# Three norms of a decoder layer moved into its feed-forward loop, one tile a unit, and two additions reordered on VectorE

## The chip, the cores and the metric

The kernel runs on one core of one Trainium2 chip. The metric is device time in microseconds (us): the median of the runs of the whole program. The engines are named as the profile names them: PE (TensorE, matmuls) and PEld (its weight loads), DVE (VectorE), ACT (ScalarE), POOL (GpSimd), and SP, which here only issues DMAs.

## What is computed

One decoder layer on 32 x 64 tokens of width 512, in three residual steps, each behind a layer norm:

```python
def _layernorm(x, axis=-1, eps=1e-05):
    m = jnp.mean(x, axis=axis, keepdims=True)
    v = jnp.var(x, axis=axis, keepdims=True)
    return (x - m) / jnp.sqrt(v + eps)
...
    x = x + _L0_attn_ref(_layernorm(x, axis=-1))
    x = x + _L0_xattn_ref(_layernorm(x, axis=-1), ctx_4096, mask_BxSxS2_bk0, fside_Bx32xSxS2_0, L0_xattn_Wq, L0_xattn_Wk, L0_xattn_Wv, L0_xattn_Wo)
    x = x + _L0_ffn_ref(_layernorm(x, axis=-1), L0_ffn_gate_qweight, ...)
```

The first step is an autocorrelation, the second cross attention with 32 heads of width 128, the third a gated feed-forward block (`gate * sigmoid(gate) * up`, then `@ Wd`) of inner width 1376 with 4-bit weights. The change concerns the end of the second step and the third.

## The kernel before

Three phases follow each other, each a block of its own with one hand-written instruction list for each engine; at the end of a block all engines meet before the next begins. Order is thus the order in which each engine's list is written, and semaphores join the lists. The 2048 tokens stand as 16 tiles of 128 tokens in `x1`, four tiles to a chunk, four chunks (0 to 3). Operands of matmuls are split into a high and a low f16 part, and a product is three matmuls (`PASSES`); "hi" below is the f16 copy that ACT makes, "lo" the f16 rest (f32 minus hi).

**Attention** (`attention_phase`) loops over 16 pairs of heads (`i`) and 4 chunks (`c`). In step (i, c) PE projects for the next step, and does the heads and the output product of this one. The output of a tile of tokens goes to `out_ps`, which has two slots: PE may write tile t only when DVE has added tile t - 2 to `x1` (`add_rows`, line 1052). DVE makes the lo parts of all projections (line 1004) and of the heads (line 1045), and the softmax (`softmax_top`, `softmax_end`, `prob_lo`; lines 1011 to 1039). SP turns the probabilities by DMA (line 745). Step (15, 2), `last_turn`, is the last that prepares another step: there `score` stands ahead of `project(2)` on PE, and on DVE the whole softmax and the lo of `v` stand ahead of the additions of the four output tiles.

**Norms ahead of the feed-forward block.** A chunk's norm (`RowNorm`) takes four `bn_stats` (`statistics`, line 1151), `bn_aggr` and a small chain of 128x4 operations for the reciprocal root (`aggregate`, `root`; lines 1163 to 1165 and 106 to 112), four `tensor_scalar` that make the normed rows (`normalise`, line 1181), all on DVE; one hi copy of 128x2048 on ACT (line 1188), one lo subtraction of 128x2048 on POOL (line 1192), and eight DMA transposes on SP into `xT` (line 1201). Chunks 0 and 1 are done in attention steps (15, 1) and (15, 2), and SP ends its list with a wait until chunk 1 is turned. Chunks 2 and 3 are done within the feed-forward loop.

**Feed-forward** (`ffn_phase`) loops over 44 units n = 11 c + j (chunk c, slice j of 128 inner columns). A unit is on PE eight groups of two matmuls (lines 1376; `ORDER` gives which of gate and up, and `group_ps` has four banks) and, between them, the 12 matmuls of the down product of unit n - 2 (line 1391). ACT scales out groups 0, 1, 4 (line 1420); DVE adds groups 2, 3 and 5, 6, 7 to them (line 1473). Then a chain over three engines makes the inner value: POOL `gate` (line 1517), ACT `sigmoid` (1426), POOL `silu` (1522), DVE `product` (1479), ACT `inner_hi` (1432), POOL `inner_lo` (1526), and PE's down product takes it. DVE's list in unit n is: group 2, product of n - 1, groups 3 and 5, what there is of a norm, the addition of a finished tile (`add_down`, line 1483), groups 6 and 7. POOL's is: `inner_lo` of n - 1, `gate`, `silu`, and at one unit the lo of a whole chunk. With `STARTS = (0, NT + 6)`, chunk 2 has its statistics in units 0 to 3, `aggregate` and the root in 4 to 6, `normalise` in 7 and 8, hi and lo in 9; chunk 3 the same from unit 17 on. PE needs chunk c turned at unit 11 c.

Of the kernel before, what the change touches and what calls it, by code (L numbers as in the profile page):

```python
# [13 lines left out]
ALU = mybir.AluOpType  # L14
# [626 lines left out]
def attention_phase(g):  # L641
# [7 lines left out]
    with ExitStack() as ctx:  # L649
# [31 lines left out]

        norms = [RowNorm(g, c + 1, c * TT, TT, norm_small, norm_xn, norm_xs[c]) for c in range(NCH - 2)]

# [28 lines left out]
        def norm_of(i, c):  # L712

            return norms[c - 1] if i == NP - 1 and 0 < c < NCH - 1 else None

# [15 lines left out]
        def _(sp):  # L731
# [26 lines left out]
            def step(i, c, more):  # L758
                if c < NCH - 2 or more and not (isinstance(i, int) and i == NP - 1):
                    sp.wait_ge(s_biased, NCH * i + c + 2)  # L760
                    load_bias(i if c < NCH - 2 else i + 1, (c + 2) % NCH)
                turn_probs(i, c)
                if i == NP - 1 and c > 1:
                    norms[c - 2].turn(sp)
# [23 lines left out]
            pairs(sp, step_and_unpack, lambda: tail.turn(sp))  # L788
            norms[1].wait_turned(sp)

# [202 lines left out]
        def _(dve):  # L993
# [81 lines left out]
            def step(i, c, more):  # L1075
# [22 lines left out]
                if more and last_turn(i, c):  # L1098
                    softmax_top(*after(i, c))
                    softmax_end(*after(i, c))  # L1100
                    prob_lo(*after(i, c))
                    proj_lo(2, *after(i, c))
                    add_rows(i, c, (0, 1))
                    dve.wait_ge(g.n_lo, norm.index)
                    norm.normalise(dve)
                    add_rows(i, c, (2, 3))
                    return
# [174 lines left out]
def ffn_phase(g):  # L1282
# [13 lines left out]
    with ExitStack() as ctx:  # L1296
# [3 lines left out]
        def sem(name):  # L1300
# [15 lines left out]
        down_ps = ctx.enter_context(nc.psum_tensor("down_ps", [P, TT, D], F32))  # L1316
        norms = [RowNorm(g, c + 1, c * TT, TT, norm_small, norm_xn, norm_xs) for c in (NCH - 2, NCH - 1)]
        STARTS = (0, NT + 6)

        s_group, s_act_out, s_dve_out = sem("f_group"), sem("f_act_out"), sem("f_dve_out")  # L1320
        s_gate, s_sig, s_silu, s_inn, s_inn_hi, s_inn_lo = (
            sem(f"f_{x}") for x in ("gate", "sig", "silu", "inn", "inn_hi", "inn_lo"))
        s_down, s_half, s_sum = (sem(f"f_{x}") for x in ("down", "half", "sum"))
        s_store, s_wd = g.s_store, g.s_wd
# [25 lines left out]
        def _(sp):  # L1350
            sp.wait_ge(g.s_d_kept, 16 * NT)
            for j in range(NT):
                sp.dma_start(wd[:, j, :, :], g.wd_kept[j]).then_inc(s_wd, 16)  # L1353
            norms[0].turn(sp)
            outv = d["out"].rearrange("b s d -> (b s) d").rearrange("(t p) d -> p t d", p=P)
            for t in range(NCH * TT):
                if t == TT:
                    norms[1].turn(sp)
                sp.wait_ge(s_sum, t + 1)
                sp.dma_start(outv[:, t:t + 1, :], x1[:, t:t + 1, :]).then_inc(s_store, 16)  # L1360
# [54 lines left out]
        def _(act):  # L1415
# [12 lines left out]
            def inner_hi(n):  # L1428
# [3 lines left out]
                act.activation(inner[:, n % RING, 0, :], inn[:, n % 2, :], ACT.Copy).then_inc(s_inn_hi, 1)  # L1432

            def half_out(tile):
                c, t = divmod(tile, TT)
# [6 lines left out]
            for n in range(UNITS):  # L1442
# [6 lines left out]
                if n > 0:  # L1449
                    inner_hi(n - 1)  # L1450
                for norm, start in zip(norms, STARTS):
                    if n == start + 9:
                        act.wait_ge(g.n_turned[norm.index - 1], 16 * 2 * TT)
                        norm.hi(act)
                if c > 0 and j == 0:
# [10 lines left out]
        def _(dve):  # L1466
            def group_out(n, b):
# [3 lines left out]
                else:  # L1471
                    dve.wait_ge(s_dve_out, 5 * n + DVE_GROUPS.index(b))
                dve.scalar_tensor_tensor(held(n, b), group_tile(b), scale(n, b), held(n, b),  # L1473
                                         ALU.mult, ALU.add).then_inc(s_dve_out, 1)

            def product(n):
                dve.wait_ge(s_silu, n + 1)
# [7 lines left out]
            for n in range(UNITS):  # L1485
# [4 lines left out]
                group_out(n, 5)  # L1490
                for norm, start in zip(norms, STARTS):
                    m = n - start
                    if 0 <= m < TT:
                        norm.statistics(dve, (m,))
                    if m == TT:
                        norm.aggregate(dve)
                    if TT <= m < TT + RSQRT_PARTS:
                        norm.root(dve, (m - TT,))
                    if m == 7:
                        dve.wait_ge(g.n_lo, norm.index)  # L1500
                        if norm.index == NCH - 1:
                            dve.wait_ge(g.n_turned[1], 16 * 2 * TT)
                    if m in (7, 8):
                        norm.normalise(dve, (2 * m - 14, 2 * m - 13))
                if added_in(n) is not None:
# [8 lines left out]
        def _(pool):  # L1514
# [9 lines left out]
            def inner_lo(n):  # L1524
                pool.wait_ge(s_inn_hi, n + 1)
                pool.tensor_tensor(inner[:, n % RING, 1, :], inn[:, n % 2, :], inner[:, n % RING, 0, :],  # L1526
                                   ALU.subtract).then_inc(s_inn_lo, 1)

            for n in range(UNITS):
                if n > 0:  # L1530
                    inner_lo(n - 1)
                gate(n)
                silu(n)
                for norm, start in zip(norms, STARTS):
                    if n == start + 9:
                        norm.lo(pool)
            inner_lo(UNITS - 1)
# [69 lines left out]
```

## Time and profile before

| | us |
|---|---|
| median of 3 runs (range) | 1999.65 (1996.74 to 2004.07) |
| the profiled execution, its own time | 2005.52 |
| its span, first to last instruction | 2003.7 |
| PE busy in the span | 1904.2 |
| attention's last matmul to the first of the feed-forward block | 1704.66 to 1706.75 |
| first start of unit 43, the last | 1985.73 |

A timeline row reads: start, duration, engine, line, operation, what it writes <- what it reads, count; in brackets the idle time ahead of it on its engine and what ended it. Several instructions of one kind in a row are merged.

### The profile page before, as it was taken

What the parts mean: (1) busy time and instruction counts of PE and PEld (TensorE: products, weight loads), DVE (VectorE), ACT (ScalarE), POOL (GpSimd) and SP (SyncE); (2) the same over time, 40 slices, a digit from 0 to 9 for tenths busy, and PEclk for the clock granted to TensorE, in tenths of its full rate; (3) what the DMA queues carried; (4) which work ended last, traced back from release to release, by engine and by line L of the source; (5) the groups of instructions that cost most, each with busy time, mean ns of one, the idle gap of its engine ahead of it and who ended that gap; (6) DMA issues with size and microseconds to landing.
All of it is one profiled execution on the core that took longest, in us unless ns stands there. A gap on an engine that the chain in (4) does not pass through costs nothing. (4 is left out here: it accounts for less than half of the span.)

```text
span 2003.7 us, 37756 instructions
## 1 busy us (share of the span) xinstructions
PE 1904.2 (95%) x16112; PEld 1063.6 (53%) x16112; DVE 1341.8 (67%) x2439; ACT 707.6 (35%) x1155; POOL 361.2 (18%) x254
## 2 busy tenths in 40 slices
PE   3888799999999999999999999999999998899998
PEld 2655455565555555556555565555655554334343
DVE  4888556666666676666666666765666657788876
ACT  3666223333232323233232323232332322454454
POOL 1343200000000001000010000010000001466665
PEclk8999899999999999999999999999999999999999
DMA  6444421222212121322212121312212112110100
GB/s 178 87 95 78 102 67 40 75 64 53 73 43 73 39 78 39 91 67 49 73 44 78 39 73 41 76 34 63 64 22 69 27 22 48 64 27 17 43 11 33
DMA packets 260105, 118.27 MB, mean 59 GB/s; under 512 B 214368, under 2 KB 245856, under 8 KB 259680
## 3 DMA queue, kind: packets, MB, share of 16 engines
q1 hardware_dynamic: 258240, 111.65, 22.5%
q10 hardware_dynamic: 1696, 4.19, 0.6%
q8 instruction: 127, 2.08, 0.4%
q14 instruction: 42, 0.34, 0.1%
HBM read 75.16 MB, written 7.08 MB: 41 GB/s over the span
## 5 line engine op out<-in xcount | busy, mean ns | idle before, releaser
L94 PE MATMUL out_ps<-wo_split,headsT 128*128 128x512 f16 x1536 | 353.6, 382 | 5.4 <-DVE x L1052 3.3
L94 PE MATMUL proj_ps<-cT,wk_split 128*128 128x512 f16 x1536 | 345.2, 382 | 5.8 <-DVE qT L1004 5.8
L94 PE MATMUL proj_ps<-xT,wq_split 128*128 128x512 f16 x1536 | 343.3, 380 | 3.7 <-DVE wq_split L996 3.7
L94 PE MATMUL proj_ps<-wv_split,cT 128*128 128x256 f16 x3072 | 346.5, 273 | 0.0
L94 PEld LDWEIGHTS proj_ps<-wv_split,cT 128*128 128x128 f16 x3072 | 295.5, 98 | 36.7
L810 POOL TENSOR_TENSOR bias<-bias,mask 128x512 f32<-128x512 f32 x64 | 85.8, 1342 | 1045.3 <-DMA bias<-in_fside_Bx32xSxS 1045.3
L94 PEld LDWEIGHTS proj_ps<-cT,wk_split 128*128 128x128 f16 x1536 | 150.8, 98 | 190.2 <-issue 6.9
L94 PEld LDWEIGHTS proj_ps<-xT,wq_split 128*128 128x128 f16 x1536 | 150.4, 98 | 186.1 <-DVE wq_split L996 4.2
L94 PEld LDWEIGHTS out_ps<-wo_split,headsT 128*128 128x128 f16 x1536 | 140.5, 98 | 189.4 <-DVE x L1052 44.8
L1004 DVE SCALAR_TENSOR_TENSOR kT<-proj_ps,kT 128x512 f16<-128x512 f32 x128 | 88.5, 691 | 197.4 <-ACT kT L930 197.4
L1376 PE MATMUL group_ps<-xT,gu_int 128*128 128x512 f16 x704 | 185.2, 383 | 15.2 <-DVE part L1473 12.2
L1004 DVE SCALAR_TENSOR_TENSOR v<-proj_ps,v 128x512 f16<-128x512 f32 x128 | 88.4, 692 | 166.1 <-ACT v L930 166.1
L1473 DVE SCALAR_TENSOR_TENSOR part<-group_ps,gu_scale,part 128x512 f32<-128x512 f32 x220 | 159.9, 746 | 59.3 <-PE group_ps L1376 26.2
L1052 DVE SCALAR_TENSOR_TENSOR x<-out_ps,x 128x512 f32<-128x512 f32 x256 | 169.3, 681 | 6.5 <-PE out_ps L94 6.5
L1004 DVE SCALAR_TENSOR_TENSOR qT<-proj_ps,qT 128x512 f16<-128x512 f32 x128 | 88.2, 690 | 125.9 <-ACT qT L930 125.8
L930 ACT ACTIVATE kT<-proj_ps 128x512 f16<-128x512 f32 x128 | 76.4, 597 | 244.4 <-PE proj_ps L94 244.4
L930 ACT ACTIVATE v<-proj_ps 128x512 f16<-128x512 f32 x128 | 76.3, 597 | 221.2 <-PE proj_ps L94 221.2
L1391 PE MATMUL down_ps<-wd_split,inner 128*128 128x512 f16 x528 | 143.0, 382 | 4.3 <-POOL inner L1526 2.5
L94 PE MATMUL high<-rowsT,room 128*128 128x256 f16 x768 | 93.2, 285 | 46.1 <-DMA rowsT<-xs 33.6
L930 ACT ACTIVATE qT<-proj_ps 128x512 f16<-128x512 f32 x128 | 76.3, 597 | 170.7 <-PE proj_ps L94 170.4
L1376 PEld LDWEIGHTS group_ps<-xT,gu_int 128*128 128x128 f16 x704 | 66.1, 98 | 108.6 <-DVE part L1473 27.3
L936 ACT ACTIVATE exps<-scores 128x512 f32<-128x512 f32 x64 | 40.4, 631 | 210.0 <-DVE scores L1021 210.0
(126 smaller groups left out, 1998.1 us busy)
## 6 DMA issues: line engine op xcount, KB each, us to landing
bias<-in_fside_Bx32xSxS SPq DMA_DIRECT2D x64, 256.0 KB, 2.9
room<-in_L_xattn_Wq SPq DMA_DIRECT2D x16, 512.0 KB, 4.0
room<-in_L_xattn_Wk SPq DMA_DIRECT2D x16, 512.0 KB, 5.0
room<-in_L_xattn_Wv SPq DMA_DIRECT2D x16, 512.0 KB, 6.0
room<-in_L_xattn_Wo SPq DMA_DIRECT2D x16, 512.0 KB, 6.7
gu_raw<-in_gu_q SPq DMA_DIRECT2D x11, 512.0 KB, 4.5
out<-x SPq DMA_DIRECT2D x16, 256.0 KB, 2.0
x<-in_x ACTq DMA_DIRECT2D x1, 3072.0 KB, 18.5
```

Source lines behind the costliest of these rows:

```text
L94: mm = eng.matmul(out, lhs(a, k), rhs(b, k), start=(first and n == 0 and m == 0), stop=(last and n == end and m == len(PASSES) - 1))
L810: pool.tensor_tensor(rows, rows, mask[:, c * NG:(c + 1) * NG, :], ALU.add).then_inc(s_biasmask, 1)
L930: act.activation(proj_target(w, c, h, 0), proj_ps[:, h, :], ACT.Copy, scale=proj_scale(w)).then_inc(s_proj_hi, 1)
L936: act.activation(e[:, :, :], s[:, :, :], ACT.Exp).then_inc(s_exp, 1)
L1004: dve.scalar_tensor_tensor(proj_target(w, c, h, 1), proj_ps[:, h, :], proj_scale(w), proj_target(w, c, h, 0), ALU.mult, ALU.subtract).then ...
L1052: dve.scalar_tensor_tensor(rows, out_ps[:, t % 2, :], 2.0 ** -(SH_V + SH_W), rows, ALU.mult, ALU.add).then_inc(s_added, 1)
L1376: mm = pe.matmul(group_ps[:, at % BANKS, :], g.gu_int[:, j, b, :], xT[:, a, b % KT, c * CH:(c + 1) * CH], start=(a == 0), stop=(a == 1))
L1391: mm = pe.matmul(down_ps[:, t, :], inner[:, n % RING, a, t * P:(t + 1) * P], wd[:, j, b, :], start=(j == 0 and m == 0), stop=(j == NT - 1 ...
L1473: dve.scalar_tensor_tensor(held(n, b), group_tile(b), scale(n, b), held(n, b), ALU.mult, ALU.add).then_inc(s_dve_out, 1)
```

## The change

Chunk 1's norm leaves attention step (15, 2); chunks 1, 2 and 3 are now all normed in the feed-forward loop, from units 0, 10 and 20 on, each in nine units: two tiles of statistics in each of the first two, the aggregate and the root in the next three, then one tile in each of four. A tile is no longer normed on DVE: ACT does it in one `Identity` with a scale and a bias for each row, then copies it to hi; POOL subtracts for lo; SP turns hi and lo of that tile. DVE adds one 128x4 operation, `norm_offset`, for the bias. In step (15, 2) DVE's additions of tiles 0 and 1 go ahead of and behind `prob_lo`.

```diff
-        norms = [RowNorm(g, c + 1, c * TT, TT, norm_small, norm_xn, norm_xs[c]) for c in range(NCH - 2)]
+        norms = [RowNorm(g, c + 1, c * TT, TT, norm_small, norm_xn, norm_xs[c]) for c in range(1)]
...
-            norms[1].wait_turned(sp)
...
                     softmax_end(*after(i, c))
+                    add_rows(i, c, (0,))
                     prob_lo(*after(i, c))
+                    add_rows(i, c, (1,))
                     proj_lo(2, *after(i, c))
-                    add_rows(i, c, (0, 1))
-                    dve.wait_ge(g.n_lo, norm.index)
-                    norm.normalise(dve)
                     add_rows(i, c, (2, 3))
...
-        STARTS = (0, NT + 6)
+        norms = [RowNorm(g, c + 1, c * TT, TT, norm_small, norm_xn, norm_xs) for c in range(1, NCH)]
+        norm_offset = sb("norm3_offset", [P, TT])
+        STARTS = (0, NT - 1, 2 * NT - 2)
...
+            def turn_norm(k):
+                norm = norms[k]
+                for t in range(TT):
+                    at = (norm.tile + t) * P
+                    for a in range(2):
+                        sp.wait_ge((s_norm_hi, s_norm_lo)[a], TT * k + t + 1)
+                        sp.dma_start_transpose(xT[:, a, :, at:at + P], norm_xs[:, a, t, :]
+                                               ).then_inc(g.n_turned[norm.index], 16)
...
-                if t == TT:
-                    norms[1].turn(sp)
+                if t in (TT, 2 * TT):
+                    turn_norm(t // TT)
...
+            def norm_tile(k, t):
+                norm = norms[k]
+                act.wait_ge(s_norm_scaled, k + 1)
+                if k > 0:
+                    act.wait_ge(s_norm_lo, TT * (k - 1) + t + 1)
+                if t == 0:
+                    act.wait_ge(g.n_turned[norm.index - 1], 16 * 2 * TT)
+                act.activation(norm_xn[:, t, :], norm.rows(t), ACT.Identity, bias=norm_offset[:, t:t + 1],
+                               scale=norm.rstd[:, t:t + 1]).then_inc(s_norm_xn, 1)
+                act.wait_ge(s_norm_xn, TT * k + t + 1)
+                act.activation(norm_xs[:, 0, t, :], norm_xn[:, t, :], ACT.Copy).then_inc(s_norm_hi, 1)
...
-                for norm, start in zip(norms, STARTS):
-                    if n == start + 9:
-                        act.wait_ge(g.n_turned[norm.index - 1], 16 * 2 * TT)
-                        norm.hi(act)
+                for k, start in enumerate(STARTS):
+                    if 0 <= n - start - 5 < TT:
+                        norm_tile(k, n - start - 5)
...
+            def norm_step(k, m):
+                norm = norms[k]
+                if m < 2:
+                    norm.statistics(dve, (2 * m, 2 * m + 1))
+                if m == 2:
+                    if k > 0:
+                        dve.wait_ge(s_norm_xn, TT * k)
+                    norm.aggregate(dve)
+                if m >= 2:
+                    norm.root(dve, (m - 2,))
+                if m == 4:
+                    dve.scalar_tensor_tensor(norm_offset[:, :], norm.mv[:, :, 0], -1.0, norm.rstd[:, :],
+                                             ALU.mult, ALU.mult).then_inc(s_norm_scaled, 1)
...
+            def norm_lo(k, t):
+                pool.wait_ge(s_norm_hi, TT * k + t + 1)
+                pool.tensor_tensor(norm_xs[:, 1, t, :], norm_xn[:, t, :], norm_xs[:, 0, t, :],
+                                   ALU.subtract).then_inc(s_norm_lo, 1)
...
-                    if n == start + 9:
-                        norm.lo(pool)
+                for k, start in enumerate(STARTS):
+                    if 0 <= n - start - 5 < TT:
+                        norm_lo(k, n - start - 5)
```

The first place is the end of attention step (15, 2) on DVE, from the last operations of the softmax on, as it stood before:

```order
L1032 RECIPROCAL row<-row 128x8
L1034 TENSOR_TENSOR exps<-exps,row 128x512
L1039 TENSOR_TENSOR probs<-exps,probs 128x512
L1004 SCALAR_TENSOR_TENSOR v<-proj_ps,v 128x512 x2
L1052 SCALAR_TENSOR_TENSOR x<-out_ps,x 128x512 x2
L1181 TENSOR_SCALAR norm_xn<-x,norm_mean_var,norm_rstd 128x512 x4
L1052 SCALAR_TENSOR_TENSOR x<-out_ps,x 128x512 x2
L1045 SCALAR_TENSOR_TENSOR headsT<-oT_ps,headsT 128x8x64 x2
```

and as it stands now (line numbers are those of the changed kernel, one or two lower here):

```order
L1031 RECIPROCAL row<-row 128x8
L1033 TENSOR_TENSOR exps<-exps,row 128x512
L1051 SCALAR_TENSOR_TENSOR x<-out_ps,x 128x512
L1038 TENSOR_TENSOR probs<-exps,probs 128x512
L1051 SCALAR_TENSOR_TENSOR x<-out_ps,x 128x512
L1003 SCALAR_TENSOR_TENSOR v<-proj_ps,v 128x512 x2
L1051 SCALAR_TENSOR_TENSOR x<-out_ps,x 128x512 x2
L1044 SCALAR_TENSOR_TENSOR headsT<-oT_ps,headsT 128x8x64 x2
```

The four normalising operations are gone, and the first two additions stand around `prob_lo` instead of behind `v`. Ahead of this piece, between the lo of `kT` and that of `headsT`, the statistics, the aggregate and the root chain (4 + 4 + 13 instructions) are gone too.

The second place is POOL in the feed-forward loop around a norm's lo, before (chunk 2, unit 9; L1517 is `gate`, L1522 `silu`, L1526 `inner_lo`):

```order
L1526 TENSOR_TENSOR inner<-inn,inner 128x512
L1517 TENSOR_TENSOR part<-part 128x512
L1522 TENSOR_TENSOR inn<-inn,part 128x512
L1192 TENSOR_TENSOR room<-room 128x2048
L1526 TENSOR_TENSOR inner<-inn,inner 128x512
```

and now (chunk 1, units 5 and 6; L1544, L1549, L1553 are the same three operations, L1558 is `norm_lo`):

```order
L1553 TENSOR_TENSOR inner<-inn,inner 128x512
L1544 TENSOR_TENSOR part<-part 128x512
L1549 TENSOR_TENSOR inn<-inn,part 128x512
L1558 TENSOR_TENSOR room<-room 128x512
L1553 TENSOR_TENSOR inner<-inn,inner 128x512
L1544 TENSOR_TENSOR part<-part 128x512
L1549 TENSOR_TENSOR inn<-inn,part 128x512
L1558 TENSOR_TENSOR room<-room 128x512
```

One pass of 2048 elements behind a `silu` has become four of 512, behind the `silu` of four units, for three chunks instead of two.

The third place is ACT in the same units, now (L1431 scales groups out, L1443 is `inner_hi`, L1437 `sigmoid`; before, L1188 stood between the last two in unit 9 alone):

```order
L1431 ACTIVATE part<-group_ps,gu_scale 128x512 x3
L1443 ACTIVATE inner<-inn 128x512
L1453 ACTIVATE room<-x,norm_offset,norm_rstd 128x512
L1456 ACTIVATE room<-room 128x512
L1437 ACTIVATE inn<-part 128x512
```

The two operations of a tile stand between `inner_hi` and `sigmoid` of each of the four units.

## Rows read from the trace of the kernel before

**Rows 1.** Timeline of attention's last two steps: PE, DVE, ACT and SP's queue.
```profile
1677.62 1.09 ACT L946 ACTIVATE headsT<-oT_ps 128x512 f16<-128x512 f32 x2 [0.23 <-PE oT_ps L94]
...
1678.16 0.95 PE L94 MATMUL score_ps<-kT,qT 128*64 128x64 f16 x48 [0.60 <-DVE kT L1004]
...
1681.02 1.29 DVE L1045 SCALAR_TENSOR_TENSOR headsT<-oT_ps,headsT 128x512 f16<-128x512 f32 x2
1682.22 0.68 DVE L1011 SCALAR_TENSOR_TENSOR scores<-score_ps,bias 128x512 f32<-128x512 f32 x1
...
1684.30 2.75 PE L94 MATMUL out_ps<-wo_split,headsT 128*128 128x512 f16 x12
...
1687.80 0.69 DVE L1039 TENSOR_TENSOR probs<-exps,probs 128x512 f16<-128x512 f32 x1 [0.70 <-ACT probs L941]
1687.84 2.50 SPq L745 DMA_TRANSPOSE probsT<-probs  x2
1688.41 1.28 DVE L1004 SCALAR_TENSOR_TENSOR v<-proj_ps,v 128x512 f16<-128x512 f32 x2
...
1690.35 4.32 PE L94 MATMUL out_ps<-wo_split,headsT 128*128 128x512 f16 x12 [3.29 <-DVE x L1052]
...
1694.60 0.95 PE L94 MATMUL oT_ps<-probsT,v 64*128 64x64 f16 x48
1694.68 10.38 SPq L1201 DMA_TRANSPOSE xT<-room  x8
...
1697.63 7.03 PE L94 MATMUL out_ps<-wo_split,headsT 128*128 128x512 f16 x24 [2.08 <-ACT headsT L946]
...
1704.69 0.69 DVE L1052 SCALAR_TENSOR_TENSOR x<-out_ps,x 128x512 f32<-128x512 f32 x1 [0.60 <-PE out_ps L94]
```

**Rows 2.** Timeline of PE in the feed-forward loop: starts of units 4 to 8, 12, 21 and 29.
```profile
1728.88 1.03 PE L1376 MATMUL group_ps<-xT,gu_int 128*128 128x512 f16 x4
...
1734.93 1.03 PE L1376 MATMUL group_ps<-xT,gu_int 128*128 128x512 f16 x4
...
1744.99 1.03 PE L1376 MATMUL group_ps<-xT,gu_int 128*128 128x512 f16 x4
...
1751.03 1.03 PE L1376 MATMUL group_ps<-xT,gu_int 128*128 128x512 f16 x4
...
1757.83 1.03 PE L1376 MATMUL group_ps<-xT,gu_int 128*128 128x512 f16 x4
...
1785.50 1.03 PE L1376 MATMUL group_ps<-xT,gu_int 128*128 128x512 f16 x4
...
1841.17 1.03 PE L1376 MATMUL group_ps<-xT,gu_int 128*128 128x512 f16 x4
...
1900.47 1.03 PE L1376 MATMUL group_ps<-xT,gu_int 128*128 128x512 f16 x4
```

**Rows 3.** Timeline of POOL and DVE in the loop: the chain, and POOL's long pass.
```profile
1733.12 1.16 POOL L1526 TENSOR_TENSOR inner<-inn,inner 128x512 f16<-128x512 f32 x1 [1.64 <-ACT inner L1432]
...
1773.29 4.07 POOL L1192 TENSOR_TENSOR room<-room 128x2048 f16<-128x2048 f32 x1
...
1773.92 3.99 DVE L1479 TENSOR_TENSOR inn<-inn,part 128x512 f32<-128x512 f32 x1
...
1826.40 0.69 DVE L1479 TENSOR_TENSOR inn<-inn,part 128x512 f32<-128x512 f32 x1
...
1832.27 0.69 DVE L1479 TENSOR_TENSOR inn<-inn,part 128x512 f32<-128x512 f32 x1
```

**Rows 4.** Timeline of ACT and PE in the loop: units 2, 3 and 5.
```profile
1717.66 0.81 PE L1391 MATMUL down_ps<-wd_split,inner 128*128 128x512 f16 x3 [1.74 <-DMA wd_split<-wd_kept]
...
1729.49 0.63 ACT L1426 ACTIVATE inn<-part 128x512 f32<-128x512 f32 x1 [2.50 <-POOL part L1517]
...
1740.06 1.49 PE L1391 MATMUL down_ps<-wd_split,inner 128*128 128x512 f16 x3
```

**Rows 5.** Groups by line with shapes kept apart, whole span: ACT's `Identity`.
```profile
L397 ACT ACTIVATE xn<-x,mix_offset,mix_rstd 128x512 f32<-128x512 f32 x30 | 22.7, 804 | 12.0 <-DVE mix_offset L517 12.0
```

More of the change, by code:

```diff
@@ L712, in norm_of @@
         def norm_of(i, c):
-            return norms[c - 1] if i == NP - 1 and 0 < c < NCH - 1 else None
+            return norms[0] if i == NP - 1 and c == 1 else None
         def unpacked_at(i, c):
@@ L762, in step @@
                 turn_probs(i, c)
-                if i == NP - 1 and c > 1:
-                    norms[c - 2].turn(sp)
+                if i == NP - 1 and c == 2:
+                    norms[0].turn(sp)
                 if c == 0 and not (isinstance(i, int) and i == NP - 1):
@@ L1316, in ffn_phase @@
         down_ps = ctx.enter_context(nc.psum_tensor("down_ps", [P, TT, D], F32))
-        norms = [RowNorm(g, c + 1, c * TT, TT, norm_small, norm_xn, norm_xs) for c in (NCH - 2, NCH - 1)]
-        STARTS = (0, NT + 6)
+        norms = [RowNorm(g, c + 1, c * TT, TT, norm_small, norm_xn, norm_xs) for c in range(1, NCH)]
+        norm_offset = sb("norm3_offset", [P, TT])
+        STARTS = (0, NT - 1, 2 * NT - 2)
         s_group, s_act_out, s_dve_out = sem("f_group"), sem("f_act_out"), sem("f_dve_out")
@@ L1322, in ffn_phase @@
             sem(f"f_{x}") for x in ("gate", "sig", "silu", "inn", "inn_hi", "inn_lo"))
+        s_norm_scaled, s_norm_xn, s_norm_hi, s_norm_lo = (
+            sem(f"f_norm_{x}") for x in ("scaled", "xn", "hi", "lo"))
         s_down, s_half, s_sum = (sem(f"f_{x}") for x in ("down", "half", "sum"))
@@ L1353, in _ @@
                 sp.dma_start(wd[:, j, :, :], g.wd_kept[j]).then_inc(s_wd, 16)
-            norms[0].turn(sp)
+            def turn_norm(k):
[6 more added lines that the diff above has]
+                                               ).then_inc(g.n_turned[norm.index], 16)
+            turn_norm(0)
             outv = d["out"].rearrange("b s d -> (b s) d").rearrange("(t p) d -> p t d", p=P)
             for t in range(NCH * TT):
-                if t == TT:
-                    norms[1].turn(sp)
+                if t in (TT, 2 * TT):
+                    turn_norm(t // TT)
                 sp.wait_ge(s_sum, t + 1)
@@ L1490, in _ @@
                 group_out(n, 5)
[L1491 to L1504, printed above, removed]
+                for k, start in enumerate(STARTS):
+                    if 0 <= n - start < 5:
+                        norm_step(k, n - start)
                 if added_in(n) is not None:
@@ L1533, in _ @@
                 silu(n)
-                for norm, start in zip(norms, STARTS):
-                    if n == start + 9:
-                        norm.lo(pool)
+                for k, start in enumerate(STARTS):
+                    if 0 <= n - start - 5 < TT:
+                        norm_lo(k, n - start - 5)
             inner_lo(UNITS - 1)
```

## The prediction

> **What bounds the kernel now.** PE is busy for 1904.2 of the span's 2003.7 us (the table above), so what matters is where PE waits. The page's slices show the dips; I then read the timeline at the two places that the change touches.
>
> The first is attention's end [rows 1]. The scores end at 1678.16 + 0.95 = 1679.11, but DVE takes them only at 1682.22: it is still in chunk 1's root chain, and then does the heads' lo (1681.02). PE's output product starts at 1684.30 and stops after two tiles, at 1687.05, because DVE's additions stand behind `prob_lo` and `v`. PE goes on at 1690.35, after 3.29 us without work, and at half rate: 4.32 us for 12 matmuls that took 2.75 before, then 7.03 for 24. That is the lower of TensorE's two clock levels, 1.2 instead of 2.4 GHz. Last, SP's list ends with chunk 1's eight transposes, until 1694.68 + 10.38 = 1705.06, next to DVE's last addition (1704.69 + 0.69 = 1705.38).
>
> The second is the feed-forward loop. An undisturbed unit takes 1734.93 - 1728.88 = 6.05 us of PE [rows 2], 0.216 for each of its 28 matmuls. The eight units in which chunk 2's norm is felt (4 to 11) take 1785.50 - 1728.88 = 56.6 us, 8.2 more than 8 x 6.05; chunk 3's (21 to 28) 59.3, 10.9 more, with additions of chunk 1's tiles in it; the nine between them 55.7, 1.2 more, for chunk 0's finished tiles. The largest single loss is unit 5, in which PE feels DVE's aggregate and first root part (groups 6 and 7 come late): 10.06 us, 4.0 too many.
>
> **Attention's end, changed.** Without statistics and root, DVE's lo of the heads (1.29) follows ACT's hi (two, from 1677.62 to 1678.71) and ends about 1679.5; the scores are taken then, 2.7 us earlier. From there to `prob_lo` it was 1687.80 - 1682.22 = 5.58 us [rows 1], so `prob_lo` could start at 1685.1. But the first addition now stands ahead of it and needs an output tile: PE's product starts at 1684.30 as before, behind its own projection, so tile 0 is out at 1685.7 (half of 2.75), added by 1686.3, `prob_lo` is done at 1687.0, and tile 1 (out at 1687.05) is added by 1687.7. PE finds both slots free in time and runs all 24 matmuls through, until 1687.05 + 12 x 0.216 = 1689.65; before, it was 1690.35 + 4.32 = 1694.67. `v` is done at 1687.7 + 1.28 = 1689.0. The transposes of the probabilities took 2.50 for the pair, from 1687.84 to 1690.34, 1.85 after `prob_lo`; now that is 1688.9. So the heads start at 1689.65, 4.95 us before 1694.60. From them to the last output product it stays 1697.63 - 1694.60 = 3.03 us; that product takes 24 x 0.216 and its end, 5.3, at the full clock, where it took 7.03. Sum: **-6.7**. If the 2.08 us ahead of that product leave PE on the lower level, 7.03 stands and the sum is -4.95. SP's wait for the transposes is gone; kept, it would hold the block's end.
>
> **The loop: what is costed at nothing.** Chunk 1's statistics put two more tiles on DVE in units 0 and 1 together, 2 x 0.69; PE waits 1.74 us for the down weights there [rows 4]. Without that cover they cost up to 1.4. ACT's tile (`Identity`, 0.80 [rows 5], and a copy of 0.63 like `sigmoid`'s pass) fits into the 2.50 us in which ACT waits for `gate` ahead of `sigmoid` [rows 4]; if it didn't, the whole chain behind it would be late. SP issues as many transposes a chunk as before. They wait behind the store of a finished tile (chunk 2's behind that of unit 16, chunk 3's behind that of unit 27), and hold later stores, for which nobody waits; the last tile's lo stands in units 8, 18 and 28, and PE needs the chunks at 11, 22 and 33.
>
> **What costs.** The aggregate with the first root part comes three times: 3 x 4.0 = 12.0. The last root part cost 1757.83 - 1751.03 - 6.05 = 0.75 in unit 7 [rows 2]; with `norm_offset` I take 1.0, and 1.5 in the two chunks where an addition stands behind it in the same unit: 4.0. The middle root part was free (unit 6, 6.04), but has an addition beside it in chunk 2 (0.7), and ACT's copies of finished tiles in chunk 3 (0.5).
>
> The tile units are new. Product, `inner_hi`, `inner_lo`, `gate`, `sigmoid`, `silu` and the next product are one ring over three engines, nearly as long as a unit: where it runs freely, products start 1832.27 - 1826.40 = 5.87 us apart [rows 3], against 6.05 on PE. `norm_lo` starts when `silu` ends, just when the product wants to. With POOL's long pass in that place the product took 3.99 us instead of 0.69, and ended at 1777.91, 0.55 after POOL's pass (1777.36) [rows 3]. A pass of 512 elements of these types takes 1.16 (`inner_lo`), so the product ends some 1.67 after `silu` instead of 0.72: the ring grows by 0.95, to 6.82, and falls back 0.78 a unit. PE bears 1.5 of that: `inner_lo` ends at 1733.12 + 1.16 = 1734.28, and the down product that takes it follows four matmuls into unit 5, at 1734.93 + 0.86 = 1735.79. So four tile units cost 4 x 0.78 - 1.5 = 1.6. Where additions stand in the same units (two in chunk 2, three in chunk 3) there is less room, and I take 2.6 and 2.9. The ring makes good only 0.18 a unit, so the double statistics of chunks 2 and 3, two units later, meet it still late: 0.65 each, between 0 and 1.4.
>
> One rule bears on the 0.95. The Trainium skill, "SBUF — State Buffer", section "Who interferes with whom", says that a VectorE instruction with two SBUF inputs and a GpSimd one that reads SBUF exclude each other: the second to issue waits until the first has finished. By that the product would need its full 0.69 behind POOL, and the twelve tile units would cost about 1.7 more in all (12 x 0.14); the row's 0.55 decides here.
>
> Together 12.0 + 4.0 + 1.2 + 1.6 + 2.6 + 2.9 + 1.3 = 25.6, where the same stretches cost 8.2 + 10.9 + 1.2 = 20.3. The loop loses **5.3**. Its bounds: -5 (tile units and statistics free, root parts 0.75 each) and +13 (each tile unit 0.95, root parts 2, statistics 1.4).
>
> **Sum.** -6.7 + 5.3 = -1.4 us, on a span of 2003.7 in an execution of 2005.52. That is 5.9 above the median of the runs, 1999.65; against the median I predict **1998.3**. A measurement of this kernel can tell about 0.5%, 10 us, from no change; the forecast is thus no change: attention's end gains, and the loop gives most of it back.
>
> **Rivals.** (1) The product gets ahead of `norm_lo`. If DVE issues first, `norm_lo` waits, in POOL's idle time of 1.64 us ahead of `inner_lo` [rows 3], and the tile units and late statistics cost nearly nothing: 1.6 + 2.6 + 2.9 + 1.3 = 8.4 less, **1990**. For it: both wait for the same `silu`, and would start within a few hundredths of each other. Against it: behind `silu` the long pass began at 1773.29 and the product at 1773.92. The Trainium skill, "SBUF — State Buffer", section "Who interferes with whom", also has the order of issue decide which of the two is blocked. Chance 0.15.
> (2) The half rate spreads, and the kernel is slower. In unit 5, behind DVE's late groups, three matmuls took 1.49 instead of 0.81 [rows 4], and I put such a stretch at 2 us, half of that unit's 4.0. If the waits of the root parts and the tile units bring on six more, they cost 12, and attention's last product at 7.03 costs 1.7: 1998.3 + 13.7 = **2012**. It decides where the waits of one unit add up to what unit 5 had. Against it: behind the wait of 1.74 in unit 2 three matmuls took 0.81 [rows 4]. 0.10.
> (3) Attention's end gains less, because the addition that now stands ahead of `prob_lo` holds it, the transposes and so the heads longer than I have it: then some 3 of the 6.7 come, and the time is **2002**. Against it: `prob_lo` is still done 1.5 us earlier than at 1688.49. 0.12.
> The forecast has 0.58, its own range 1993 to 2005; 0.05 is left over.
>
> **How the numbers follow.** The range, 1988 to 2008, holds the forecast, (3) and most of (1), and leaves out (2). Faster by over 0.5% (below 1989.7): half of (1) and a little of the rest, 0.10. Slower by over 0.5% (above 2009.6): most of (2), 0.08. Within: 0.82.
>
> **What would show it.** Right: the last 24 output matmuls in 5.3 us and attention's end 6 to 7 us earlier; three units of about 10 us (3, 13, 23); products of about 1.6 us in twelve units, and PE losing some 0.8 us in the later ones of each four. Wrong: products of 0.69 in the tile units (1); matmuls at half rate in many units (2); PE idle for 2 us or more between the second and third output tile of step (15, 2), or ahead of the heads (3); or ACT late at `sigmoid`, with the tile's copy ahead of it.

## The result and the profile after

The changed kernel takes 1995.6 us in the median of 13 runs (1990.52 to 1998.67), the kernel before, beside it, 2003.72 in 13 runs (1996.74 to 2005.93). The ratio is 0.996, its 95% interval 0.9951 to 0.9969: 8 us, less than the 0.5% taken as the bound of no change, but clear of zero. The forecast was a gain of 1.4 us. The profiled execution took 1995.6, with a span of 1993.5.

The end of attention in the timeline of the changed kernel (start, duration, engine, line, operation; in brackets the idle time ahead and what ended it):

```profile
1678.48 0.95 PE L94 MATMUL score_ps<-kT,qT 128*64 128x64 f16 x48 [0.60 <-DVE kT L1003]
1678.57 1.29 DVE L1044 SCALAR_TENSOR_TENSOR headsT<-oT_ps,headsT 128x512 f16<-128x512 f32 x2
1679.77 0.68 DVE L1010 SCALAR_TENSOR_TENSOR scores<-score_ps,bias 128x512 f32<-128x512 f32 x1
...
1684.62 5.34 PE L94 MATMUL out_ps<-wo_split,headsT 128*128 128x512 f16 x24
...
1686.12 0.69 DVE L1051 SCALAR_TENSOR_TENSOR x<-out_ps,x 128x512 f32<-128x512 f32 x1 [1.46 <-PE out_ps L94]
1686.73 0.68 DVE L1038 TENSOR_TENSOR probs<-exps,probs 128x512 f16<-128x512 f32 x1
...
1689.90 0.88 PE L94 MATMUL oT_ps<-probsT,v 64*128 64x64 f16 x48
...
1692.85 5.34 PE L94 MATMUL out_ps<-wo_split,headsT 128*128 128x512 f16 x24 [2.07 <-ACT headsT L945]
...
1698.23 0.69 DVE L1051 SCALAR_TENSOR_TENSOR x<-out_ps,x 128x512 f32<-128x512 f32 x1 [0.60 <-PE out_ps L94]
...
1699.24 1.02 PE L1387 MATMUL group_ps<-xT,gu_int 128*128 128x512 f16 x4 [1.05 <-PEq L649]
```

Against [rows 1]: the heads' lo comes 0.1 us behind the scores instead of 2.9; the 24 output matmuls run through in 5.34 where they stopped for 3.29, and so do the last 24. From the start of the scores to the end of the last addition it is 1698.92 - 1678.48 = 20.44 us, where it was 1705.38 - 1678.16 = 27.22. The loop starts 0.32 behind that addition; before, 1.37.

The loop, in the same timeline: PE in units 3 and 13, which feel DVE's aggregate and first root part of units 2 and 12, and DVE and POOL around them.

```profile
1714.91 1.26 POOL L1544 TENSOR_TENSOR part<-part 128x512 f32<-128x512 f32 x1
1714.94 1.25 DVE L1163 TENSOR_SCALAR norm_var<-norm_mean_var 128x4 f32<-128x4 f32 x1
...
1716.91 1.27 POOL L1549 TENSOR_TENSOR inn<-inn,part 128x512 f32<-128x512 f32 x1 [0.74 <-ACT inn L1437]
1717.03 1.17 DVE L110 SCALAR_TENSOR_TENSOR norm_rstd<-norm_guess,norm_rstd 128x4 f32<-128x4 f32 x1
...
1719.04 0.60 PE L1387 MATMUL group_ps<-xT,gu_int 128*128 128x512 f16 x2 [1.77 <-DVE part L1496]
...
1720.35 0.81 PE L1402 MATMUL down_ps<-wd_split,inner 128*128 128x512 f16 x3
...
1745.95 1.15 POOL L1558 TENSOR_TENSOR room<-room 128x512 f16<-128x512 f32 x1
1746.02 1.63 DVE L1517 TENSOR_TENSOR inn<-inn,part 128x512 f32<-128x512 f32 x1
...
1752.83 1.63 DVE L1517 TENSOR_TENSOR inn<-inn,part 128x512 f32<-128x512 f32 x1
...
1780.72 0.17 DVE L1163 TENSOR_SCALAR norm_var<-norm_mean_var 128x4 f32<-128x4 f32 x1
...
1780.74 1.27 POOL L1544 TENSOR_TENSOR part<-part 128x512 f32<-128x512 f32 x1
...
1780.92 1.12 DVE L106 TENSOR_SCALAR norm_guess<-norm_var 128x4 int32<-128x4 int32 x1
...
1782.67 0.16 DVE L110 SCALAR_TENSOR_TENSOR norm_rstd<-norm_guess,norm_rstd 128x4 f32<-128x4 f32 x1
```

The tile units are as forecast: the product takes 1.63 us behind `norm_lo` (0.69 alone, [rows 3]), and the ring takes 1752.83 - 1746.02 = 6.81. In all twelve tile units the product ends 0.55 us behind `norm_lo`, as it did behind the long pass of [rows 3]; the 0.69 behind it, by which the prediction reckoned 1.7 us more, did not come. What differs is the first root part. In unit 2 two of its steps, 0.17 us each alone, are held: `L1163` beside `gate` takes 1.25 and `L110` beside `silu` 1.17. PE waits 1.77 us; but behind that wait three matmuls take 0.81, where [rows 4] had 1.49. In unit 12 one step is held instead of two, because `L1163` comes 0.02 ahead of `gate`.

### The profile page after: what moved, and what is told of

It reads as the page before. It is cut to its first block and busy times, and to the rows that moved or that the text cites. A ratio compares the mean times of both kernels' runs of the same rounds, so it can differ in the third digit from the quotient of the medians.

```text
span 1993.5 us, 37783 instructions
## 1 busy us (share of the span) xinstructions
PE 1901.1 (95%) x16112; PEld 1059.4 (53%) x16112; DVE 1339.7 (67%) x2430; ACT 717.6 (36%) x1176; POOL 361.1 (18%) x263
```

## The experiments

The columns but for the ratio are read from the timeline of one profiled execution of each kernel. "Attention's end" is the time from the last 48 score matmuls ahead of the last attention step (1678.16 before) to the first feed-forward matmul; "loop" is from there to the start of unit 43; "aggregate units" are the losses, against 6.04 us, of the units that feel the aggregate with the first root part (in the last three kernels, which have the chain behind the product, it is two units each for chunks 2 and 3).

| kernel | ratio to before (95% interval) | attention's end | loop | aggregate units |
|---|---|---|---|---|
| before | | 28.59 | 278.98 | 4.02, 4.08 |
| before, again | | 28.60 | 275.90 | 1.63, 2.41 |
| adds_only | 1.0002 (0.9990 to 1.0014) | 27.99 | 276.79 | 2.37, 1.23 |
| before_unheld | 1.0000 (0.9988 to 1.0012) | 27.62 | 279.81 | 4.06, 4.07 |
| attention_alone | 0.9965 (0.9952 to 0.9977) | 20.76 | 277.07 | 2.37, 4.05 |
| changed | 0.9960 (0.9951 to 0.9969) | 20.76 | 276.25 | 2.38, 1.24, 1.23 |
| changed, again | | 20.76 | 277.58 | 4.05, 1.23, 1.23 |
| norm_only | 0.9965 (0.9954 to 0.9976) | 21.45 | 274.68 | 1.32, 1.24, 1.23 |
| sp_held | 0.9966 (0.9954 to 0.9979) | 22.33 | 275.91 | 1.40, 1.23, 1.23 |
| three_whole | 1.0001 (0.9988 to 1.0014) | 22.44 | 282.94 | 2.37, 1.24, 1.23 |
| lo_behind | 0.9944 (0.9926 to 0.9962) | 20.76 | 272.19 | 2.38, 1.23, 1.23 |
| chain_behind | 0.9948 (0.9928 to 0.9968) | 20.77 | 273.34 | 0.44, 1.36, 1.12 |
| both_behind | 0.9922 (0.9906 to 0.9937) | 20.77 | 268.54 | 0.44, 1.36, 1.10 |
| both_early | 0.9934 (0.9922 to 0.9947) | 20.77 | 268.65 | 0.44, 2.16, 1.11 |

The loop column holds a loss in unit 2, where PE waits for the down weights, of 0.6 to 4.2 us from one profile to another, and of 1.96 and 4.21 in two kernels with the same loop (before and adds_only).

**The two halves.** The attention half alone, on the old loop:

```diff
-            norms[1].wait_turned(sp)
...
+                    add_rows(i, c, (0,))
                     prob_lo(*after(i, c))
+                    add_rows(i, c, (1,))
                     proj_lo(2, *after(i, c))
-                    add_rows(i, c, (0, 1))
-                    dve.wait_ge(g.n_lo, norm.index)
-                    norm.normalise(dve)
                     add_rows(i, c, (2, 3))
```

Chunk 1's norm and its transposes are taken out too, and PE's wait for them at unit 11. Chunk 1's rows thus stay without a norm, and only the time of this kernel counts.

> The kernel before with the attention half of the change alone: chunk 1's norm is left out altogether (its tokens are not normed, the feed-forward block takes what stands in that place of xT), its transposes and SP's wait with it, and the additions of step (15, 2) stand as in the change. The loop is the old one, with two norms. Theory A (three norms a tile at a time cost what two cost the old way, so that the whole gain is attention's): the scores to the first feed-forward matmul take 20.8 us instead of 28.6, the loop loses 16 to 20 us as before, and the time falls by 7 to 9 us, as the changed kernel's. Theory B (the forecast: the loop gives 5.3 us back): this kernel is 4 to 6 us faster than the changed one, 12 to 14 below the kernel before.

It came out at 0.9965, within the interval of the changed kernel's 0.9960: theory A. So the whole gain is attention's as far as these runs can tell, and the loop takes the third norm in without getting longer. The next run takes the new way of norming back, and does the three norms by whole chunks (`normalise` on DVE, one hi and one lo of 128x2048):

> The changed kernel, with its three norms in the loop done by whole chunks as the two were before: from the fifth unit on DVE normalises two tiles in each of two units, and in the unit behind them ACT copies 128x2048 to hi and POOL subtracts 128x2048 for lo. Statistics and roots stand as in the change. Theory A (a tile a unit is what keeps the loop's loss down: before, the units of normalising and of the long pass lost 4.1 us in chunk 2 and 5.8 to 6.7 in chunk 3, against 2.1, 3.1 and 3.9 now): these stretches lose 4, 5 and 6 us, 15 where it is 9 now, and the time is 5 to 7 us above the changed kernel's. Theory B (ACT and POOL do as much either way, only elsewhere): the time is within 1.5 us of the changed kernel's.

Theory A: all of the gain is gone (1.0001), and the loop takes 282.94 us, 6.8 above the mean of 276.1 over the four profiles of the change's loop (changed twice, norm_only, sp_held). The stretches of normalising and of the long pass lose 4.1, 4.9 and 6.4 us. Its attention's end is 22.44 because the last output product ran at half rate, 7.03 us, which the prediction had as its lower end for that step; of the ten profiles of kernels without chunk 1's norm in attention this is the only one. The run takes back two things at once, ACT's place in the norm and the cut into tiles, and doesn't measure them apart. Its timeline shows what a tile a unit avoids:

```profile
1751.79 4.07 POOL L1190 TENSOR_TENSOR room<-room 128x2048 f16<-128x2048 f32 x1
1752.42 3.99 DVE L1513 TENSOR_TENSOR inn<-inn,part 128x512 f32<-128x512 f32 x1
```

The product is held for 3.99 us here, as in [rows 3], and for 3.99 and 4.52 in chunks 2 and 3.

**Attention's end taken apart.** First the additions alone, with chunk 1's norm left on DVE:

```diff
                     softmax_end(*after(i, c))
+                    add_rows(i, c, (0,))
                     prob_lo(*after(i, c))
+                    add_rows(i, c, (1,))
                     proj_lo(2, *after(i, c))
-                    add_rows(i, c, (0, 1))
```

> The kernel before with one part of the change alone: the additions of tiles 0 and 1 of attention step (15, 2) ahead of and behind prob_lo; chunk 1's norm stays where it was. Theory A (SP's wait for chunk 1's transposes sets the end of the attention block): PE no longer stops 3.29 us between tiles 1 and 2, and the last output matmul ends 2 to 3 us earlier (at about 1702 instead of 1704.66), but the first feed-forward matmul starts 1.7 us behind the end of the transposes, which start only 0.3 earlier: at 1706.4 instead of 1706.75, so that nearly nothing is gained, 0.4 us or less. Theory B (the block's end is set by DVE's last addition): the first feed-forward matmul comes 2 to 3 us earlier and so does the end.

```profile
1689.15 1.91 ACT L1189 ACTIVATE room<-norm_xn 128x2048 f16<-128x2048 f32 x1 [3.40 <-DVE norm_xn L1182]
...
1690.97 1.06 ACT L946 ACTIVATE headsT<-oT_ps 128x512 f16<-128x512 f32 x2
1691.09 10.36 SPq L1202 DMA_TRANSPOSE xT<-room  x8
...
1692.97 8.07 PE L94 MATMUL out_ps<-wo_split,headsT 128*128 128x512 f16 x24 [3.47 <-DVE headsT L1045]
...
1701.08 0.69 DVE L1052 SCALAR_TENSOR_TENSOR x<-out_ps,x 128x512 f32<-128x512 f32 x1 [0.60 <-PE out_ps L94]
```

PE's stop fell from 3.29 to 0.71 us, and nothing was gained (1.0002). The loop started at 1703.15, 1.70 behind the end of the transposes, as theory A has it. But the last output matmul, which theory A had 2 to 3 us earlier, ended only 0.6 earlier against the scores. PE waited 3.47 us for the heads, because ACT's copy of chunk 1's norm (1.91) stood ahead of their hi, and the product then ran in part at half rate (8.07, at a mean granted clock of 0.66). DVE's last addition came 0.6 us earlier and the loop's start 0.6 too, so this run doesn't part the two theories. Then the norm's removal alone, that is the change with the two additions put back behind `v`:

> The changed kernel with the additions of step (15, 2) put back behind v; chunk 1's norm stays in the feed-forward loop. Theory A (the norm's leaving DVE is what attention gains from, the additions add little): PE waits about 0.8 us between tiles 1 and 2, the heads start 1.0 later than 1689.90 and the feed-forward block starts at about 1700.2 instead of 1699.24; the time is 1 us above the changed kernel's. Theory B (the additions are the larger part): PE waits 2 us or more there and goes on at half rate, and the feed-forward block starts 2.7 to 4 us later.

Attention's end took 21.45 instead of 20.76: the additions are worth 0.7 us, the norm's leaving the rest. Theory A; PE's wait was 0.52. The second profile of the kernel before shows that the norm holds the block's end by more than DVE's time:

> The kernel before, unchanged, for a second profile. In the first, units 5 and 22 of the feed-forward loop (aggregate and first root part) lost 4.02 and 4.08 us, some 1.6 of it in a stretch of matmuls at half rate behind the wait (rows of 1.49 us for 3 matmuls, where 0.81 is usual); in the changed kernel the same wait of 1.77 us was followed by full rate. Theory A: the half rate belongs to the place in this program and comes again: both units lose 3.8 to 4.2, with a row of 1.4 us or more for three matmuls. Theory B: it comes by chance: at least one of the two units loses only 2.3 to 2.8, with no such row.

```profile
1691.50 10.38 SPq L1201 DMA_TRANSPOSE xT<-room  x8
...
1693.38 5.34 PE L94 MATMUL out_ps<-wo_split,headsT 128*128 128x512 f16 x24 [2.64 <-ACT headsT L946]
...
1698.76 0.69 DVE L1052 SCALAR_TENSOR_TENSOR x<-out_ps,x 128x512 f32<-128x512 f32 x1 [0.60 <-PE out_ps L94]
...
1703.57 6.81 PE L1376 MATMUL group_ps<-xT,gu_int 128*128 128x512 f16 x18 [4.84 <-PEq L649]
```

Here the output products ran at the full clock, and the last addition ended 24.48 us behind the scores instead of 27.22. The loop started as late as before, 28.60, and both times 1.69 behind the end of the eight transposes (1703.57 - 1701.88; 1706.75 - 1705.06). DVE's end moved by 2.7 us and the loop's start did not, which points to SP's list. On the loop's units this run fits theory B, as unit 22 lost 2.41 and unit 5 only 1.63, both without half rate; the half rate is taken up below. Is it the wait at the end of SP's list, or the transposes?

```diff
-            norms[1].wait_turned(sp)
```

> The kernel before without one line: SP's wait for chunk 1's transposes at the end of attention (PE waits for them anyway at unit 11). Everything else, chunk 1's norm on DVE included, is as before. In two profiles of the kernel before, the time from the last score matmuls of attention to the first feed-forward matmul was 28.59 and 28.60 us, although DVE's last addition ended 2.7 us earlier in the second. Theory A (that wait sets the block's end; DVE's freed time only comes out because the wait went with it): the feed-forward block starts 0.3 us behind the last addition, 24.8 us behind the scores where the output product runs at the full clock (27.5 where it is at half rate), and the time falls by 2 to 4 us, half of the change's gain, with no norm moved. Theory B (DVE's norm work is what attention pays for): the start comes at most 1 us earlier, and the time stays within 1 us.

```profile
1695.38 10.39 SPq L1200 DMA_TRANSPOSE xT<-room  x8
...
1697.26 5.34 PE L94 MATMUL out_ps<-wo_split,headsT 128*128 128x512 f16 x24 [2.64 <-ACT headsT L945]
...
1702.64 0.69 DVE L1051 SCALAR_TENSOR_TENSOR x<-out_ps,x 128x512 f32<-128x512 f32 x1 [0.60 <-PE out_ps L94]
...
1706.47 5.78 PE L1375 MATMUL group_ps<-xT,gu_int 128*128 128x512 f16 x19 [3.87 <-PEq L649]
```

The numbers are theory B's (1.0 us earlier, time unchanged), but not for its reason: DVE's last addition is done 3.14 us before the loop starts. Without the wait SP still has the transposes in its list, 1.30 us each, and the loop starts 0.70 behind the last of them. Theory A named the right queue and the wrong part of it: the wait is worth 1.0 us, and the rest goes with the transposes' own time in SP's list. The opposite test puts eight transposes (chunk 0's, a second time) and a wait into the changed kernel:

```diff
+                if i == NP - 1 and c == 3:
+                    norms[0].wait_turned(sp)
+                    norms[0].turn(sp)
...
+            sp.wait_ge(g.n_turned[1], 2 * 16 * 2 * TT)
```

> The changed kernel, with chunk 0's eight transposes issued a second time where chunk 1's stood before (same data to the same place), and a wait for them at the end of SP's list in attention. Theory A (that wait held the block's end in the kernel before, by the 1.05 us that the changed kernel gained beyond the forecast): the transposes end at about 1699.2 (1688.7 plus 10.4), and the first feed-forward matmul starts 1.5 to 1.8 us behind that, at about 1700.9 instead of 1699.24, with DVE's last addition unchanged at 1698.9. Theory B (the gap ahead of the first feed-forward matmul has another cause): it starts within 0.4 us of the last addition, at 1699.2 to 1699.5.

```profile
1689.17 10.40 SPq L1203 DMA_TRANSPOSE xT<-room  x8
...
1698.67 0.69 DVE L1055 SCALAR_TENSOR_TENSOR x<-out_ps,x 128x512 f32<-128x512 f32 x1 [0.60 <-PE out_ps L94]
...
1701.26 6.16 PE L1391 MATMUL group_ps<-xT,gu_int 128*128 128x512 f16 x20 [2.62 <-PEq L649]
```

The loop starts 1.69 behind the transposes' end again, and 1.57 later in all (22.33 against 20.76): theory A. In the time this is not to be told from the changed kernel (0.9966 and 0.9960).

**The aggregate, and the half rate.** The changed kernel's second profile:

> The changed kernel, unchanged, for a second profile. Theory A (the half-rate stretches behind the first root part need the place where the old loop had it, and come there in some executions only): the units that feel the first root part (3, 13, 23) lose 1.2 or 2.4 us, without a row of 1.4 us for three matmuls. Theory B (they come by chance in any unit with a wait of that length): at least one of the three has such a row and loses 3 us or more.

```profile
1713.48 1.16 DVE L110 SCALAR_TENSOR_TENSOR norm_rstd<-norm_guess,norm_rstd 128x4 f32<-128x4 f32 x1
...
1715.48 0.60 PE L1387 MATMUL group_ps<-xT,gu_int 128*128 128x512 f16 x2 [1.75 <-DVE part L1496]
...
1717.07 1.48 PE L1402 MATMUL down_ps<-wd_split,inner 128*128 128x512 f16 x3
...
1718.35 1.80 PE L1387 MATMUL group_ps<-xT,gu_int 128*128 128x512 f16 x4
```

Theory B: the same unit 3 that had full rate in the first profile loses 4.05 here, with a row of 1.48. By stretches (length in us; busy time and count of PE, PEld, DVE, ACT and POOL; the granted clock; DMA):

```profile
1714.60:1717.00 2.40, 1.26 (x4) 0.37 (x5) 2.25 (x5) 0.00 (x0) 0.02 (x1) 0.89 0.00 0
1717.00:1718.20 1.20, 1.20 (x4) 0.44 (x3) 0.54 (x1) 0.89 (x2) 0.00 (x0) 0.50 0.00 0
```

The granted clock falls to 0.50, the 1.2 GHz level, soon behind the wait, which ends at 1715.48. Attention's end has the same difference: behind PE's stop of 3.29 us in the first profile of the kernel before, 12 output matmuls took 4.32, and behind one of 3.30 in the second they took 2.76. Over all profiles with the chain behind group 5, a unit in which the chain was held twice, by `gate` and by `silu`, lost 2.4 us or 4.05: twelve such units, six of each kind. Where it was held once (losses of 1.2 to 1.7) the half rate never came, in sixteen units. In all 28, the chain was held twice where its first 128x4 step (`L1163` in the changed kernel) started behind `gate`, and once where it started ahead of it. Units 13 and 23 were of the second kind in all six profiles of kernels that have them with the chain there. What decides whether the clock falls behind the longer wait, the runs don't tell.

The last tests ask whether being held by POOL, and not the length of the chain, is what the loop pays for.

```diff
                 if n > 0:
                     product(n - 1)
+                for k, start in enumerate(STARTS):
+                    if 2 <= n - start < 5:
+                        norm_step(k, n - start)
                 group_out(n, 3)
                 group_out(n, 5)
                 for k, start in enumerate(STARTS):
-                    if 0 <= n - start < 5:
+                    if 0 <= n - start < 2:
                         norm_step(k, n - start)
```

> The changed kernel, with the aggregate and the three root parts on DVE moved from behind group 5 to right behind the product of their unit, where POOL waits 1.7 us for inner_hi. Now the nine units with a part of that chain lose 8 us together (1.3, 0.2, 0.65; 1.2, 0.8, 1.1; 1.2, 0.2, 1.2), because the chain stands ahead of groups 6 and 7 and single steps of 0.17 us take 1.1 to 1.25 beside POOL's gate and silu. Theory A (that collision makes the chain long): the chain takes 1.6 to 2 us, group 3 comes 1 us later, gate 0 to 0.5 later, groups 6 and 7 in time; a unit loses 0.4 or less, the nine together 3, and the time falls by 4 to 5 us. Theory B (the length of the chain itself is what PE feels): the same delay goes into the ring through group 3 and gate, the nine units lose 6 to 8 us, and the time stays within 1.5 us.

```profile
1707.57 0.17 DVE L1163 TENSOR_SCALAR norm_var<-norm_mean_var 128x4 f32<-128x4 f32 x1
1707.78 0.17 DVE L106 TENSOR_SCALAR norm_guess<-norm_var 128x4 int32<-128x4 int32 x1
...
1707.99 1.17 POOL L1556 TENSOR_TENSOR inner<-inn,inner 128x512 f16<-128x512 f32 x1 [1.47 <-ACT inner L1443]
1708.19 1.00 DVE L108 SCALAR_TENSOR_TENSOR norm_guess<-norm_rstd 128x4 f32<-128x4 f32 x1
```

The steps that were held by `gate` and `silu` take 0.17; only `L108` runs into `inner_lo` (1.00). The loop is 2.8 us shorter than the mean of 276.1, and by the ratios (0.9948 against 0.9960) the time falls by 2.4, though the two intervals overlap: theory A's mechanism at half its size. The middle root parts lose 0.1 or less, and so does the last one in chunk 1; where an addition follows the last one in the same unit, 1.37 and 1.17 stay. In chunks 2 and 3 the aggregate with the first root part costs as much as it did (1.36 and 1.12 for 1.24 and 1.23), now over two units, so that what is gained there lies in chunk 1 alone. Next `norm_lo`:

```diff
             def norm_lo(k, t):
                 pool.wait_ge(s_norm_hi, TT * k + t + 1)
+                pool.wait_ge(s_inn, STARTS[k] + 5 + t + 1)
```

> The changed kernel, with norm_lo on POOL waiting for the product of its unit too, so that DVE's product goes first and POOL's pass second. In the changed kernel the twelve tile units and the double statistics behind them lose about 9 us (2.1, 3.1 and 3.9 us in the three chunks). Theory A (the cost is the product that waits for norm_lo): the products take 0.69 again, norm_lo falls into POOL's idle 1.7 us ahead of inner_lo, which comes 0.2 late (0.69 + 1.16 + 0.05 against 1.7); a tile unit loses 0.1 or less, these stretches lose 3 us together, and the time falls by 5 to 6 us. Theory B (the cost is POOL's fourth pass in the ring, wherever it stands): inner_lo comes 1 us later for it, the units lose 0.7 as now, and the time stays.

```profile
1741.63 0.69 DVE L1517 TENSOR_TENSOR inn<-inn,part 128x512 f32<-128x512 f32 x1
1742.46 1.16 POOL L1559 TENSOR_TENSOR room<-room 128x512 f16<-128x512 f32 x1 [0.87 <-DVE inn L1517]
1743.58 1.16 POOL L1553 TENSOR_TENSOR inner<-inn,inner 128x512 f16<-128x512 f32 x1
...
1748.02 0.69 DVE L1517 TENSOR_TENSOR inn<-inn,part 128x512 f32<-128x512 f32 x1
```

Theory A in the product (0.69); the loop is 3.9 us shorter and the time, by the ratios (0.9944 against 0.9960, intervals that overlap again), 3.2, where 5 to 6 were expected. The tile units and the double statistics lose 3.9 us where they lost 8.4; a tile unit costs 0.35, not 0.1: `inner_lo` starts 1.95 behind the product's start, and 1.43 in the free ring of [rows 3] (1827.83 - 1826.40, by the same timeline), so the ring is 1748.02 - 1741.63 = 6.39, still longer than a unit. The two edits together:

> The changed kernel with both moves of the two runs before this one: norm_lo behind the product, and the root chain behind the product of its unit. By theory A of both, their gains add, 9 to 11 us below the changed kernel (about 1985), and the loop's units 3 to 30 lose 6 us or less where they lose 16 to 17 now. By theory B of either, that part of the gain is missing.

The loop takes 268.54, 7.6 below the mean of 276.1, and the time is 1986.77 us in the median, 0.9922 of the kernel before, 7.6 us below the changed kernel by the ratios. Its interval, 0.9906 to 0.9937, lies clear of the changed kernel's. The two gains add (2.8 + 3.9 = 6.7), at three quarters of the size expected, and this version beats the kernel before and the change. An attempt to lift the last root parts out of the units with additions, `STARTS = (0, NT - 3, 2 * NT - 3)`:

> The kernel with norm_lo behind the product and the root chain behind the product, and with chunks 2 and 3 normed two and one units earlier (starts 0, 8, 19 instead of 0, 10, 20), so that the last root part (units 12 and 23) has no addition of a finished tile beside it, and the tile units (13 to 16, 24 to 27) have four. Without the shift, the unit that feels that part loses 1.37 us in chunk 2 and 1.16 in chunk 3. Theory A (it is the addition in the same unit that makes it cost): these two fall to 0.3 or less, the tile units stay at 0.4 or less, and the time is 1 to 2 us lower. Theory B (DVE's load over the whole stretch decides, wherever the parts stand): tile units with additions lose 0.7 to 0.8 each instead, and the time stays or rises by up to 2 us.

Theory B: the last root parts became free, but the tile units with an addition beside them lost 0.62 to 0.85, and the first unit of chunk 2's aggregate 1.81 instead of 0.66; the loop is as long (268.65).

## Why the forecast held, and where it was off

The time came 2.7 us under the forecast's 1998.3, and that it came so near is in part luck. The gain is 8.1 us where 1.4 were forecast; but the forecast started from the median of three runs of the kernel before, 1999.65, and thirteen have 2003.72, which hides 4.1 of the 6.7 that are missing. Attention's gain was there; the loop's loss of 5.3 was not.

- **Attention's end, -6.7.** Measured 6.8 to the last addition, by the steps named: no stop between tiles 1 and 2, both output products at the full clock, the additions in the softmax's gaps. To the loop's start it was 7.8. The step "next to DVE's last addition" was mis-sized: SP's list ended the block 1.05 us later than DVE would have. More than that, 2.7 of the 6.8 were a half-rate stretch of the profiled execution that lay under SP's transposes and cost nothing. In an execution without it DVE ends 24.48 - 20.44 = 4.0 us earlier, and 3.8 come from SP's list (its end stood 4.12 behind the last addition, 0.32 now): 1.0 its wait, 2.8 the transposes. The sum is 7.8 either way.
- **Aggregate and first root part, 3 x 4.0 = 12.0.** This term failed: measured 2.38 + 1.24 + 1.23 = 4.85, and 6.5 in the second profile. The three units of about 10 us took 8.4, 7.3 and 7.3. The 4.0 was read from one execution in which both units had the half rate; a second profile of the same kernel has 1.63 and 2.41. And in units 12 and 22 POOL holds the chain once instead of twice. All terms of the sum together measure 17.45 in the first profile where 25.6 were forecast, and 7.15 of that difference is this one.
- **Last and middle root parts, 4.0 and 1.2.** Measured 0.64 + 1.10 + 1.24 = 2.98, and 0.22 + 0.82 + 0.22 = 1.26.
- **Tile units, 1.6, 2.6 and 2.9.** Measured 1.7, 2.7 and 3.1; the product took 1.61 to 1.63 in eleven of the twelve units (1.08 in the first), the ring 6.81 for 6.82. The double statistics cost 0.40 each for 0.65.
- **Costed at nothing.** ACT's tile: in the tile units `sigmoid` still waits 1.13 us or more for `gate`, so it holds. The statistics hold unit 2 back by 0.60 us (in the first profiles it starts 8.69 behind the loop's start for 8.09), and the wait for the down weights behind takes up what it can: from the loop's start to unit 3 it is 16.36 for 16.09, and over all profiles 15.92 to 18.35 with the old loop and 15.98 to 17.18 with the new.
- **The loop's sum.** Forecast a loss of 5.3; the loop is 276.1 us in the mean of four profiles with the new scheme, 277.7 in five with the old, with a spread of 3 to 4 in each. So no loss is to be seen.
- **Rivals.** (1), the product ahead of `norm_lo`, did not come by itself; made by hand, it shortens the loop by 3.9 us and not the 8.4 that I gave it, because `inner_lo` is then late. (2) did not spread: the second profile of the changed kernel has the half rate in one unit of the loop, the first in none. (3) did not come: PE does not stop between the second and third output tile.

The Trainium skill, "SBUF — State Buffer", section "Who interferes with whom", says that `tensor_scalar` on VectorE can take both port pairs and then shuts out GpSimd or is shut out, whole, by order of issue. The trace agrees for `L1163`: one input, 0.17 alone, issued 0.03 us behind `gate`, it ended at 1716.19, and `gate` at 1716.17.

## To carry to other kernels

A block ends with its last list, and a queue of DMAs counts with its own time: before you price an engine's saving at a block's end, see in two profiles which list ends last there. A loss read from one execution may hold a stretch at half rate that the next execution lacks; take the wait and the clock's part as two terms. On VectorE and GpSimd, place small chains where the other engine idles: the same work moved by a few instructions was worth 7.6 us here.

## What was not expected of the hardware

Steps of 128x4 elements, 0.17 us alone, take 1.0 to 1.3 us where they start just behind a GpSimd pass of 512 elements, `tensor_scalar` of f32 and int32 with one input among them. The granted clock fell to 0.50 behind PE's wait of 1.75 us in one profile and stayed at 1.00 behind one of 1.77 in another. Eight DMA transposes of 128x512 f16 keep SP's list busy for 10.4 us even where nobody waits for them there, and hold the block's end.
